# Attention on one core: the order of TensorE's work within a chunk, dealt out per key tile instead of per pair of tiles

## The diff under test

The steps of a chunk were counted in 16 pairs of key tiles and are now counted in 32 tiles. Where the maxima stand, behind which tile the 11 slots come, and where fin, prep, the copy of the sums, the reciprocal and the low halves of q and k stand is given by new tables. Of the maxima that belong to a tile the first comes right behind its score, the others behind its slots. Slots 8 and 9 now come behind tile 31, ahead of the row maxima's transposes; before, slot 9 came behind them, at the start of the next chunk. Banks, buffers, the instructions and their number stay as they were.

```diff
-        slot_at = {3: (0,), 4: (1,), 6: (2,), 7: (3,), 9: (4,), 10: (5,), 12: (6,), 14: (7,), 15: (8,)}
-        slot_late = {0: (9,), 2: (10,)}
-        peaks = (3, 1, 3, 3, 4, 1, 3, 2, 1, 4, 3, 0, 3, 1)
-        COPY, FIN, RECIP, NUM, PROJ, ADD, PREP, HI, LO, ROWS_AT = 2, 4, 5, 6, 7, 8, 9, 10, 11, PAIRS - 1
+        slot_at = {7: (0,), 11: (1, 2), 16: (3,), 18: (4,), 22: (5,), 26: (6, 7), 31: (8, 9)}
+        slot_late = {5: (10,)}
+        peaks = (1, 2, 0, 0, 1, 3, 0, 2, 1, 0, 1, 3, 0, 1, 1, 0, 3, 0, 2, 2, 0, 0, 1, 2, 1, 1, 0, 1, 0, 1, 2, 0)
+        COPY, RECIP, HI = 4, 8, 23
+        FIN, NUM, PROJ, ADD, PREP, LO = 9, 10, 12, 14, 23, 25
...
@@ ScalarE
-                    for j in range(PAIRS):
-                        if j % 2 == 0:
+                    for e in range(ET):
+                        j = e // 2
+                        if e % 4 == 0:
...
-                        for k in range(2):
-                            act.wait_ge(b_mm, bm.next())
-                            nc.scalar.activation(P[:, j % NP, k, :], S[:, 2 * (j % 2) + k, :], ACT.Exp,
-                                                 scale=t.qk_scale[:, 1:2]).then_inc(exp_done, 1)
-                        if before and j == COPY:
+                        act.wait_ge(b_mm, bm.next())
+                        nc.scalar.activation(P[:, j % NP, e % 2, :], S[:, e % SBANKS, :], ACT.Exp,
+                                             scale=t.qk_scale[:, 1:2]).then_inc(exp_done, 1)
+                        if before and e == COPY:
                             copy_sums()
...
@@ TensorE
-                    for k in slot_late[0] if before else ():
-                        slot(k, before[0], 1 - q, 1)
                     pe.wait_ge(m_ready, mrd.next())
...
-                        pair_scores(h, c, j, 0)
-                        entries(0)
-                        pair_scores(h, c, j, 1)
-                        entries(1)
-                        for k in slot_late.get(j, ()) if before and j > 0 else ():
+                    for e in range(ET):
+                        tile_scores(h, c, e)
+                        for what in at[e][0:1]:
+                            if what == ("max", ABLK - DT) and last:
+                                consumed(lay, "prep")
+                            entry(lay, what, *nxt)
+                        for k in slot_late.get(e, ()) if before else ():
                             slot(k, before[0], 1 - q, 1)
...
-                        for k in slot_at.get(j, ()):
+                        for k in slot_at.get(e, ()):
                             slot(k, h, q, 0)
-                        if j == ROWS_AT and (not last or prepped(h, more)):
+                        if e == ET - 1 and (not last or prepped(h, more)):
                             max_rows(lay)
-                        entries(2)
+                        for what in at[e][1:]:
+                            entry(lay, what, *nxt)
                         if before:
-                            finish(lay, j, *before)
-                        if j == PREP and prepped(h, more):
+                            finish(lay, e, *before)
+                        if e == PREP and prepped(h, more):
                             prep(lay, "prep", (h + 1) % HEADS, c)
-                        entries(3)
```

More of the change, by code:

```diff
@@ L206 @@
 BANKS = 3
+SBANKS = 4
 class RingLayout:
@@ L272, in attention @@
         MC = sb("max_cols", [128, DT, 2], F16)
-        S, A, O = pst("scores", [128, 4, CH]), pst("ring", [128, BANKS, CH]), pst("out_acc", [128, CH])
+        S, A, O = pst("scores", [128, SBANKS, CH]), pst("ring", [128, BANKS, CH]), pst("out_acc", [128, CH])
         xb_ready, ready, primed, v_ready = sem("xb_ready"), sem("l0_ready"), sem("l0_primed"), sem("v_ready")
@@ L291, in ring @@
+        COPY, RECIP, HI = 4, 8, 23
+        FIN, NUM, PROJ, ADD, PREP, LO = 9, 10, 12, 14, 23, 25
         def ring(h, c, more):
-            at = [[] for _ in range(PAIRS)]
+            at = [[] for _ in range(ET)]
             if c < LAST or h < HEADS - 1 or more:
-                for j, k in enumerate(peaks):
-                    at[j] += [("max", sum(peaks[:j]) + i) for i in range(k)]
+                for e, k in enumerate(peaks):
+                    at[e] += [("max", sum(peaks[:e]) + i) for i in range(k)]
@@ L297, in ring @@
             if (h, c) == (HEADS - 1, 0) and more:
                 for g in range(ET // 4):
-                    at[4 + g].append(("v", g))
+                    at[9 + 2 * g].append(("v", g))
             return at
         prepped = lambda h, more: h < HEADS - 1 or more
-        shares = lambda e: [e[0:1], e[1:2], e[2:3], e[3:]] if len(e) != 1 else [[], e, [], []]
         def layout(h, c, more, before):
             lay = RingLayout()
-            for j, e in enumerate(ring(h, c, more)):
-                share = shares(e)
-                for what in share[0] + share[1]:
+            for e, entries in enumerate(ring(h, c, more)):
+                for what in entries[0:1]:
@@ L311, in layout @@
                     lay.put(what)
-                if j == ROWS_AT and (c < LAST or prepped(h, more)):
+                if e == ET - 1 and (c < LAST or prepped(h, more)):
                     lay.put("rows", counted=False)
-                for what in share[2]:
+                for what in entries[1:]:
                     lay.put(what)
-                if before and j == FIN:
+                if before and e == FIN:
                     lay.put("fin", hold=True)
-                if before and j == PROJ and before[0] == HEADS - 1:
+                if before and e == PROJ and before[0] == HEADS - 1:
@@ L319, in layout @@
                     lay.put("proj", hold=True)
-                if j == PREP and prepped(h, more):
+                if e == PREP and prepped(h, more):
                     lay.put("prep", hold=True)
-                for what in share[3]:
-                    lay.put(what)
                 for k, what in ((NUM, "fin"), (ADD, "proj"), (LO, "prep")):
-                    if j == k:
+                    if e == k:
                         lay.release(what)
@@ L383, in _ @@
         def _(dve):
-            for s, k in ((ring_free[0], 1), (ring_free[1], 1), (ring_free[2], 1), (exp_done, 4), (pv_done, 2 * SLOTS), (sum_done, ADDS), (o_copied, 1), (primed, 1)):
+            for s, k in (*[(f, 1) for f in ring_free], (exp_done, 4), (pv_done, 2 * SLOTS), (sum_done, ADDS), (o_copied, 1), (primed, 1)):
                 nc.vector.memset(M4[:, 0:1], 0.0).then_inc(s, k)
@@ L422, in row_max, with finish @@
                 nc.vector.tensor_copy(QS[nh % 2][96:98, cols(nc_)], bank[96:98]).then_inc(m_ready, 1)
-            def finish(lay, j, b, h, c):
-                if j == NUM:
+            def finish(lay, e, b, h, c):
+                if e == NUM:
                     bank, free = taken(lay, "fin")
@@ L428, in finish @@
                     nc.vector.tensor_tensor(AO[rows(h), cols(c)], bank[0:HD], RS[:], ALU.mult).then_inc(free, 1)
-                if j == ADD and h == HEADS - 1:
+                if e == ADD and h == HEADS - 1:
                     bank, free = taken(lay, "proj")
@@ L438, in chunk @@
                     nxt = ((h + 1) % HEADS, 0) if last else (h, c + 1)
-                    for j in range(PAIRS):
-                        for what in at[j]:
+                    for e in range(ET):
+                        for what in at[e]:
                             if what == ("v", 0):
@@ L444, in chunk @@
                         if before:
-                            finish(lay, j, b, *before)
-                        if j == LO and prepped(h, more):
+                            finish(lay, e, b, *before)
+                        if e == LO and prepped(h, more):
                             split_low(lay, "prep", (h + 1) % HEADS, c)
-                        if j == ROWS_AT and (not last or prepped(h, more)):
+                        if e == ET - 1 and (not last or prepped(h, more)):
                             row_max(lay, *nxt)
@@ L456, in batch @@
                 heads(dve, chunk, lambda h: rc.per([lays[h, 1, more]]) + [(hid, int(prepped(h, more))), (ms, 2), (rsd, 1), (pv, SLOTS)])
-                for j in (NUM, ADD):
-                    finish(tail, j, b, HEADS - 1, LAST)
+                for e in (NUM, ADD):
+                    finish(tail, e, b, HEADS - 1, LAST)
                 rc.advance(tail)
@@ L508, in chunk @@
                             act.wait_ge(sum_done, sm.value(last_of(p) - (ADDS if j < NP else 0)))
-                        for k in range(2):
-                            act.wait_ge(b_mm, bm.next())
-                            nc.scalar.activation(P[:, j % NP, k, :], S[:, 2 * (j % 2) + k, :], ACT.Exp,
-                                                 scale=t.qk_scale[:, 1:2]).then_inc(exp_done, 1)
-                        if before and j == COPY:
+                        act.wait_ge(b_mm, bm.next())
```

(38 more changed lines are left out.)

## The program it belongs to

```
xn = group_norm(x, gn_w, gn_b)                       # B=4, C=128, H*W=4096
qkv = einsum('oc,bchw->bohw', qkv_w, xn) + qkv_b
q, k, v = qkv.reshape(B, 3, 4, 32, 4096)             # 4 heads of 32 channels
attn = softmax(einsum('bhcd,bhce->bhde', q, k) * C ** (-0.5), axis=-1)   # 4096 x 4096
out = einsum('bhde,bhce->bhcd', attn, v)
out = einsum('oc,bchw->bohw', proj_w, out) + proj_b
return out + xn
```

## Baseline

| | before |
|---|---|
| median of three runs | 6379.6 us (6378.76 to 6379.66) |
| the profiled execution, its own time | 6382.09 us |
| its span in the trace | 6380.2 us |
| TensorE busy | 5726.3 us (90%) |
| VectorE busy | 5240.8 us (82%) |
| GpSimd busy | 4956.1 us (78%) |
| ScalarE busy | 4349.7 us (68%) |
| maxima, L401 VectorE | 2602.8 us, 685 ns each |
| exponentials, L511 ScalarE | 2497.6 us, 690 ns each |
| sums, L373 GpSimd (without the first of each chunk) | 3255.4 us, 1272 ns each |

### One profiled run, no edit

One profiled execution on the slowest core, in us unless ns is written; L12 is line 12 of the kernel. 1 busy time (PEld: TensorE's weight loads), 2 busy tenths in 40 slices (PEclk: granted clock), 3 DMA queues, 4 the chain that ended last, 5 costly groups with the idle time before them and its releaser, 6 DMA issues. The chain is left out here.

```text
span 6380.2 us, 97770 instructions
## 1 busy us (share of the span) xinstructions
PE 5726.3 (90%) x24940; PEld 1842.9 (29%) x24940; DVE 5240.8 (82%) x6585; ACT 4349.7 (68%) x6882; POOL 4956.1 (78%) x3376
## 2 busy tenths in 40 slices
PE   5999999999999999999999999868888888888878
PEld 2222222222222222222222222223333333333335
DVE  7777777777777777777777777559999999999986
ACT  3777766777767677777677777666666666666633
POOL 2888887888888888888788888627877877877851
PEclk8999999999999999999999999979999999999989
DMA  1000000000000000000000000014444444444421
GB/s 64 0 1 1 0 1 1 1 1 0 1 1 0 2 0 1 1 0 1 1 0 1 0 0 1 4 54 141 143 141 145 143 142 143 142 144 141 146 77 53
DMA packets 80501, 293.39 MB, mean 46 GB/s; under 512 B 6725, under 2 KB 8560, under 8 KB 79728
## 3 DMA queue, kind: packets, MB, share of 16 engines
q1 hardware_dynamic: 78988, 289.68, 13.2%
q10 hardware_dynamic: 1252, 0.64, 0.0%
HBM read 279.81 MB, written 10.49 MB: 45 GB/s over the span
## 5 line engine op out<-in xcount | busy, mean ns | idle before, releaser
L373 POOL TENSOR_TENSOR prob_sums<-prob_sums,probs 128x512 f32<-128x512 f32 x2560 | 3255.4, 1272 | 534.8 <-ACT probs L511 358.0
L511 ACT ACTIVATE probs<-scores,qk_scale 128x512 f32<-128x512 f32 x4096 | 2497.6, 690 | 985.3 <-PE scores L572 961.0
L401 DVE TENSOR_REDUCE block_max<-ring 128x1 f32<-128x512 f32 x4096 | 2602.8, 685 | 620.9 <-PE ring L551 611.6
L551 PE MATMUL ring<-k_stack,q_stack 96*128 96x512 f16 x4096 | 1570.1, 389 | 124.7 <-DVE k_stack L412 82.1
L1204 POOL TENSOR_TENSOR l_state_c<-l_state,l_bc_rows 128x1024 f32<-128x1024 f32 x512 | 1203.7, 2360 | 401.3 <-DVE l_state L1166 396.5
L585 PE MATMUL out_acc<-probs,v_tiles 128*32 128x512 f32 x8192 | 1478.9, 606 | 38.6 <-POOL prob_sums L373 30.1
L572 PE MATMUL scores<-q_stack,k_stack 98*128 (+1 forms) x4096 | 1404.5, 384 | 39.4 <-DVE q_stack L422 22.1
L586 PE MATMUL out_acc<-probs,ones_sq 128*1 128x512 f32 x2560 | 1308.1, 592 | 0.0
L1166 DVE TENSOR_TENSOR_SCAN l_state<-l_decay,l_h_in 128x1024 f32<-128x1024 f32 x512 | 1170.1, 2285 | 16.6
L984 PE MATMUL l_y_acc<-l_state_c,l_ident 128*128 128x512 f32 x2048 | 1023.2, 634 | 178.4 <-POOL l_state_c L1204 178.3
L1096 ACT ACTIVATE l_decay<-l_delta,l_A 128x504 f32<-128x504 f32 x1024 | 669.7, 706 | 377.4 <-DVE l_state L1166 229.4
(11 more groups left out here) (220 smaller groups left out, 3956.0 us busy)
## 6 DMA issues: line engine op xcount, KB each, us to landing
l_bc_rows<-l_bc_dram SPq DMA_DIRECT2D x256, 1024.0 KB, 5.1
x_all<-in_x SPq DMA_DIRECT2D x4, 2048.0 KB, 15.0
out<-out_tile SPq DMA_DIRECT2D x32, 256.0 KB, 2.0
l_bc_dram<-l_bc_rank SPq DMA_DIRECT2D x32, 64.0 KB, 4.9
conv_wt<-in_l_wt SPq DMA_DIRECT2D x1, 576.0 KB, 22.6
conv_wr<-in_l_wr SPq DMA_DIRECT2D x1, 576.0 KB, 3.6
qk_w<-in_qk_w ACTq DMA_DIRECT2D x1, 256.0 KB
l_w_in<-in_l_w_in SPq DMA_DIRECT2D x1, 256.0 KB
```

Of the source, the lines that this page charges most:

```text
L373: nc.gpsimd.tensor_tensor(PA[:, q, :], src(0) if i == 0 else PA[:, q, :], src(e), ALU.add).then_inc(sum_done, 1)
L401: nc.vector.reduce_max(M8[:, n % DT, n // DT:n // DT + 1], bank, AX.X).then_inc(free, 1)
L511: nc.scalar.activation(P[:, j % NP, k, :], S[:, 2 * (j % 2) + k, :], ACT.Exp, scale=t.qk_scale[:, 1:2]).then_inc(exp_done, 1)
L551: m = nc.tensor.matmul(bank, QS[nh % 2][0:96, bass.ds(nc_ * CH + (n % DT) * 128, 128)], KS[nh % 2][0:96, (n // DT) * CH:(n // DT + 1) * CH ...
```

## A guess before measuring

TensorE's in-order queue was taken to bound the attention. About 1.5 us of bank waits won, less 0.9 us more idle, gave 0.6 us per chunk, 128 x 0.6 = 77 us: 6305 us, range 6215 to 6415 us (8 in 10).

## Measured

The kernel now needs 1.4% less time.

The changed kernel takes 6287.85 us (median of four runs, 6283.74 to 6301.32) against 6379.63 us before: a ratio of 0.9858, 95% interval 0.9846 to 0.9871, or 91.8 us less.

The account below looks back on a forecast made before the run.

Parts of the forecast that it names:

- The pace is set by TensorE's in-order queue and its waits for ring banks: In the attention, TensorE's nearly always busy queue sets the pace; only its head's waits for a bank can be won.
- 1.5 us of 1.8 us of bank waits come back per chunk: In each attention chunk, waits of 1.2 us on maxima and 0.6 us on q and k mostly vanish, 1.5 us won.
- The held banks are covered by two groups of value tiles: Behind each held bank in a chunk, two value groups give TensorE 2 us of work needing no ring bank.
- 0.9 us more idle per chunk, because nothing covers the cast: At a chunk's end, groups 8 and 9 precede the transposes, leaving the cast uncovered: 0.9 us more idle per chunk.
- The way to the other side: Attention: cast costs 0.9 us, a quarter of bank waits goes as VectorE blocks; about 6437 us; slower had chance 0.29.
- The sum, 77 us: Over the attention's 128 chunks, the gains less the added idle time make 0.6 us less per chunk, 77 us.

## Looking back

### Why the prediction was right

The main cause: in a chunk of the changed kernel TensorE's queue stands less often behind a ring bank (one of the three PSUM banks that maxima, normalisation and q and k share) that VectorE has not freed. The matmuls of the ring started 232.9 us later in all than TensorE could have started them before, and 26.4 us later after: 1.6 us less per chunk of 512 queries. The waits of its weight loads on VectorE's maxima fell from 691.3 us (1350 waits) to 154.1 us (440), its own wait on the bank of q and k from 82.1 to 12.8 us. The median chunk reaches its last exponential 1.6 us earlier, loses 0.9 us again behind it, and 128 x 0.7 = 90 us is nearly the measured 91.8 us. With the maxima alone put back to their tiles of before these late starts are 434 us in all and the kernel took 6649.4 us: the delay comes back, and the time with it.

All three tables have to go together, as putting them back one at a time showed: with the places of the value groups of before (the groups of three key tiles that TensorE adds, times v, to the output bank) the kernel took 6762.5 us, with the maxima's places of before (four of them moved behind the low parts of k) 6649.4 us, with the steps of the held banks (normalisation, q and k) of before 6671.4 us, all slower than the 6380 us of before.

Point by point:

- **The pace is set by TensorE's in-order queue and its waits for ring banks.** Right for the sign, in every run (the chunk of 31.52 us that was shown is a long one, the median is 30.2 us); but it isn't TensorE alone. With the new order in the tiles 0 to 11 only, tile 12 came 1.0 us earlier than before and tile 16 at the same time as before, since eight maxima in a row ran at VectorE's 0.62 us each (6401.2 us). A wait taken away in one stretch is met again in the next if the maxima there are not spaced by value groups.
- **1.5 us of 1.8 us of bank waits come back per chunk.** Right. The prediction counted of each wait only what exceeds the running matmul, 1.2 us per chunk behind maxima and 0.6 us behind q and k; the starts of the matmuls give 142.8 / 128 = 1.1 and 84.4 / 128 = 0.7 us, of which 0.2 us in all are left. That so much of it would go was assumed and not worked out, and in part it is luck: other places of the maxima, with the rest as changed, bring more late starts than there were before (434 us).
- **The held banks are covered by two groups of value tiles.** Right for the time: with only the steps of q and k put back, so that groups 6 and 7 no longer follow them, the kernel took 6532.2 us (+244), with only those of the normalisation 6411.4 us (+124). But the 0.6 us of waiting for q and k themselves did not go by this cover. With their steps put back that wait stays at 5.2 us, and the maxima behind are what TensorE waits for; with only the maxima put back it is 124.0 us, though the groups still follow the bank. It hangs on where the maxima stand.
- **0.9 us more idle per chunk, because nothing covers the cast.** The size was right, 3.2 us instead of 2.3 us from a chunk's last exponential to the next chunk's first; the reason was wrong. With value group 9 alone put back behind the transposes, over the cast, the median chunk stayed at 29.5 us and the kernel took 6267.8 us, 20 us less where 110 should have come. The wait moved from the cast (1.13 to 0.28 us) to the transposes (0.29 to 1.12 us). What lengthens the end is that VectorE's last four maxima are made three to five tiles later, and the row maximum, transposes and cast hang on them whatever TensorE does: with the maxima put back, the last four at tiles 26 and 27, and both groups still ahead of the transposes, the end took 2.5 us. That the size came out is luck. Most of the 20 us are TensorE's granted clock, at half for 76 us of the attention with group 9 back and for 107 us without.
- **The way to the other side: VectorE blocks on the reciprocal right behind the held bank.** It does so more often, 92 times instead of 5, but for 71.9 us instead of 60.1 us in all, so little was lost there.
- **The sum, 77 us, was the sum of parts.** The measured 91.8 us is near it, but the parts can't be had singly, which the prediction didn't say: taken alone against before, the new maxima cost 300 us (6684.8 us). The reckoning took the new order to be fitted as well as the old one, and it was; for a change of one table it would have been wrong by hundreds of us.

Not settled: how much each table brings by itself, since every part that was run alone had a mismatch of its own. The 1.6 us won and 0.9 us lost per chunk are read from the traces of the two orders. No run had all three tables of before in the loop counted by 32 tiles, so what the recounting itself does is not measured apart.

### What to carry to other kernels

Where engines with fixed orders share a few buffers, an order is best taken as one object, as it was here: places of fillers, of held buffers and of producers have to be changed together, and to undo a part tells how well the parts are fitted, not what each brought. Look for the work that needs no contended buffer (here the value groups) and put it under each hold; and see that the engine which frees the buffers has enough work ahead of each of its own waits. Ahead of a claim that a wait costs time, move the work that would cover it: if the wait turns up next door, a chain on another engine sets the end.

### What the runs showed of the hardware

A VectorE instruction of four elements per partition took 1.2 us. The line that scales the row maxima (128x4, f16 from f32) has a median of 432 ns in the changed kernel (424 before), but 1182 to 1224 ns in the four kernels with the groups, the held banks, both or the steps of q and k put back. With the steps of q and k put back, the statistics of that line (min/median/max) and then the timeline around one of them:

```profile
L416 DVE TENSOR_SCALAR max_cols<-row_max x128: 172/1209/1241, 110.8 to 4216.4; 128x4 f16<-128x4 f32 x128
```

```profile
1014.34 2.62 POOL L371 TENSOR_TENSOR prob_sums<-prob_sums,probs 128x512 f32<-128x512 f32 x2
1014.45 1.19 DVE L416 TENSOR_SCALAR max_cols<-row_max 128x4 f16<-128x4 f32 x1
1015.67 0.17 DVE L418 SCALAR_TENSOR_TENSOR max_cols<-row_max,max_cols 128x4 f16<-128x4 f32 x1
```

The instruction starts 0.11 us after an add of GpSimd and ends at 1015.64 us, when that add (1.27 us from 1014.34) is over; the next one takes its 0.17 us. In the changed kernel it begins late in an add and takes 0.33 us. With the steps of q and k put back 122 of the 128 start while an add of GpSimd runs, and each of these ends 0.03 us behind the end of that add; the 6 others take 0.17 us. In the changed kernel 115 start so and end 0.03 us behind in the median, 0.14 us at most, and 13 stand free. So its time is what is left of GpSimd's add, and where it falls depends on the order of everything else. The Trainium skill, "SBUF — State Buffer", section "Who interferes with whom", says that `tensor_scalar` can enter a mode that takes the port pair shared with GpSimd, and that whoever comes second is blocked for the whole instruction; the trace agrees, with the 1.19 us above. That this instruction runs in that mode no trace shows. The wait of the transposes that hang on it is 119.8 us with the steps of q and k put back and 50.8 us in the changed kernel. At 1209 - 432 = 777 ns a chunk, up to 128 x 0.777 = 99 us of the 244 us lost there may be this, of which 69 us show as TensorE's longer wait; no run took it away by itself, so that share is argued, not shown.

TensorE's granted clock, too, differs from order to order. In the attention it was at 1.2 GHz, half of full, for 76 us before, for 107 us in the changed kernel, and for 169, 209 and 284 us with the steps of the normalisation, of q and k, and of both put back. With both put back, a chunk of the heads 0 to 2 with one 3.4 us stretch of it mostly lasted 33.4 us, and one without 31.8 us.
